# Attention and two mixtures of experts in one kernel: the order of small steps in three stages is changed

### What is the reference?

```python
x = x + tanh(g_xattn[0]) * L0_xattn(layernorm(x), ctx, ctx, mask, ...)     # attention 1
x = x + tanh(g_ffn[0])   * L0_ffn(layernorm(x), ...)                       # mixture 1
x = x + tanh(g_xattn[1]) * L1_xattn(layernorm(x), ctx, ctx)                # attention 2
x = x + tanh(g_ffn[1])   * L1_ffn(layernorm(x), ...)                       # mixture 2
# x, ctx: (8, 256, 256) float32

def L0_ffn(xt, ...):            # 15 experts, hidden 256, top 3
    shared = relu(xt @ sW1 + sb1) @ sW2 + sb2
    top_p, top_i = top_k(softmax(xt @ router_W + router_b), 3)
    return shared + sum of top_p * (relu(xt @ eW1[e] + eb1[e]) @ eW2[e] + eb2[e])

def L1_xattn(q, k, v):          # the order of rows doesn't change it: w = softmax(q k / 4) v
    ...

def L1_ffn(h, ...):             # 8 experts, hidden 1024, top 2
    normed = h * rsqrt(mean(h * h) + 1e-08) * norm_weight
    shared = maximum(normed @ sw1 + sb1, 0) @ sw2 + sb2
    scores, idx = top_k(sigmoid(normed @ router_w.T), 2)
    w = scores / (sum(scores) + 1e-06)
    return shared + sum of w * (maximum(normed @ ew1[e] + eb1[e], 0) @ ew2[e] + eb2[e])
```

### What was edited?

Attention 2: the context is turned ahead of x for the first batch; G tiles are fetched three batches ahead in place of two; the two low halves of mixture 2's shared weights are made by VectorE in its last two steps, and no longer by GpSimd; a batch's statistics for mixture 2 come directly after its x, its scaling and turning two steps later and its logits three.

Mixture 1: XG is fetched and turned by halves of 128 rows, each half with its own semaphores; VectorE copies the table columns ahead of the low parts of the hidden activations; TensorE does all three products of one hidden chunk before the next chunk.

Mixture 2: routing groups are tiles 0 to 11 and 12 to 15 in place of two groups of eight; its steps (pick, index, mark, weigh, rows) are set between and inside the shared blocks.

```diff
-GROUPS = (((0, 6), (6, 10), (10, 14), (14, 16)), ((0, 8), (8, 16)))
+GROUPS = (((0, 6), (6, 10), (10, 14), (14, 16)), ((0, 12), (12, 16)))
...
                 def into(src, r):
                     sp.wait_ge(r0["meta"], r + 1)
+                    sp.wait_ge(r0["xt0"], r + 1)
+                    sp.dma_start(XG[:, 0, :], src[0:P, :]).then_inc(r0["xg0"], 16)
                     sp.wait_ge(f0["xt"], r + 1)
-                    sp.dma_start(XG[:], tiles(src)).then_inc(f0["xg"], 16)
+                    sp.dma_start(XG[:, 1, :], src[P:BLK, :]).then_inc(r0["xg1"], 16)
...
-            fetch0(0)
-            fetch0(1)
+            for b in range(3):
+                fetch0(b)
             def att1(b, par):
-                if has(b, 2):
-                    fetch0(b + 2)
+                if has(b, 3):
+                    fetch0(b + 3)
...
+                send(m, f, 0, *GROUPS[1][0])
                 pool.wait_ge(r0["w1l"], M0.E + 1)
                 load_first1(pool, 2)
-                for h, (lo, hi) in enumerate(GROUPS[1]):
-                    send(m, f, h, lo, hi)
+                send(m, f, 1, *GROUPS[1][1])
...
             def att1(b, par):          # GpSimd
-                if has(b, -1):
-                    power_shift(2, f1, b - 1, 1 - par)
                 if has(b, 2):
                     power_shift(0, s1, b + 2, par)
+                power_shift(2, f1, b, par)
                 if has(b, -1):
                     power(3, f1["ve2"], f1["rstd2"], b - 1, 1 - par)
-                if b == 1:
-                    shared_low(0)
-                if b == B - 2:
-                    shared_low(1)
...
+                def turn_in(r):
+                    for i, (ready, done) in enumerate(((r0["xg0"], r0["xt0"]), (r0["xg1"], f["xt"]))):
+                        pe.wait_ge(ready, 16 * (r + 1))
+                        for c in range(C):
+                            mm = pe.transpose(pX[:, c, i * P:(i + 1) * P], XG[:, i, c * P:(c + 1) * P], ident[:])
+                        mm.then_inc(done, 1)
                 def one(q, r, par):
...
                     for hc in range(m.HC):
                         hidden(hc, (h1, l1), xgH, True, False)
-                    pe.wait_ge(f["xgL"], r + 1)
-                    for hc in range(m.HC):
+                        if hc == 0:
+                            pe.wait_ge(f["xgL"], r + 1)
                         hidden(hc, (h1,), xgL, False, True).then_inc(r0["h"], 1)
-                    pe.wait_ge(f["xg"], 16 * (r + 2))
-                    turn(pX, XG, f["xt"])
+                    turn_in(r + 1)
...
                 shared(0)              # TensorE, mixture 2
-                for b in (B - 2, B - 1):
-                    mix_turn(f, b)
-                    mix_logits(m, f, b)
+                mix_turn(f, B - 2)
+                mix_logits(m, f, B - 3)
+                pe.wait_ge(f["xa"], B - 1)
                 shared(1)
+                mix_turn(f, B - 1)
+                mix_logits(m, f, B - 2)
+                pe.wait_ge(f["xa"], B)
                 shared(2)
                 ranks(m, f, 0)
+                mix_logits(m, f, B - 1)
...
             def att1(b, par):          # TensorE
-                if has(b, -2):
-                    mix_turn(f1, b - 2)
+                if has(b, -3):
+                    mix_logits(M1, f1, b - 3)
                 pe.wait_ge(s1["eT"], b + 1)
...
                 project(pO, EXT, CTXS[:, par], s1["av"])
                 if has(b, -2):
-                    mix_logits(M1, f1, b - 2)
+                    mix_turn(f1, b - 2)
...
                 def expert(q, par, n): # VectorE, mixture 1
...
                     with dve.Fori(lo, hi) as r:
+                        meta_in(r + 1)
                         for hc in range(m.HC):
...
                 shared(0)              # VectorE, mixture 2
+                mix_logits(m, f, B - 3)
+                shared(1, [(pick, 0)])
                 mix_logits(m, f, B - 2)
+                index(0)
+                shared(2, [(mark, 0)])
+                weigh(0)
                 mix_logits(m, f, B - 1)
-                choose(0)
-                with dve.Fori(1, 3) as b:
-                    shared(b)
+                shared(3, [(rows, 0)])
+                pick(1)
+                index(1)
+                shared(4, [(mark, 1), (weigh, 1)])
                 first_low(1, 1)
-                rows(0)
-                choose(1)
-                with dve.Fori(3, 5) as b:
-                    shared(b)
-                rows(1)
+                shared(5, [(rows, 1)])
                 tables()
+                shared(6)
                 second_low(1, 1)
...
             def att1(b, par):          # VectorE
-                if has(b, -1):
-                    mix_stats(M1, f1, b - 1, 1 - par)
+                if b >= B - 2:
+                    shared_low(b - B + 2)
...
-                if has(b, -1):
-                    mix_mean_square(f1, b - 1, 1 - par)
+                if has(b, -2):
+                    mix_scale(f1, b - 2, par)
...
-                if has(b, -2):
-                    mix_logits(M1, f1, b - 2)
+                dve.wait_ge(s1["x"], NI * (b + 1))
+                mix_stats(M1, f1, b, par)
                 if has(b, -1):
-                    mix_scale(f1, b - 1, 1 - par)
-                dve.wait_ge(s1["x"], NI * (b + 1))
+                    mix_mean_square(f1, b - 1, 1 - par)
+                if has(b, -3):
+                    mix_logits(M1, f1, b - 3)
             unrolled(att1)
-            mix_stats(M1, f1, B - 1, 1)
+            mix_scale(f1, B - 2, 0)
```

More of the change, by code:

```diff
@@ L264, in program @@
         f0 = stage("mix0", MIX)
-        r0 = stage("ex0", "pad b2 w1h w1l w2h w2l h hT hL y yd meta carried moved0 moved1 g0 g1 sum")
+        r0 = stage("ex0", "xg0 xg1 xt0 pad b2 w1h w1l w2h w2l h hT hL y yd meta carried moved0 moved1 g0 g1 sum")
         f1 = stage("mix1", MIX + "yread hL pad room cw bw stored moved0 moved1 carried sq ve2 rstd2 xh")
@@ L609, in _ @@
             carry().then_inc(f0["xt"], 1)
+            carry(1).then_inc(r0["xt0"], 1)
             pool.wait_ge(f0["tables"], 1)
@@ L631, in _ @@
                 carry(6).then_inc(r0["carried"], 1)
-            def shared_low(k):
-                pool.wait_ge(f1["w2s"], 3)
-                pool.tensor_tensor(even[2 * k + 1][:], SHARED[1][k], even[2 * k][:].bitcast(F32), ALU.subtract).then_inc(f1["w2s"], 1)
             for b in range(2):
@@ L642, in att1 @@
             def att1(b, par):
-                if has(b, -1):
-                    power_shift(2, f1, b - 1, 1 - par)
                 if has(b, 2):
                     power_shift(0, s1, b + 2, par)
+                power_shift(2, f1, b, par)
                 if has(b, -1):
                     power(3, f1["ve2"], f1["rstd2"], b - 1, 1 - par)
-                if b == 1:
-                    shared_low(0)
-                if b == B - 2:
-                    shared_low(1)
             unrolled(att1)
-            power_shift(2, f1, B - 1, 1)
             power(3, f1["ve2"], f1["rstd2"], B - 1, 1)
@@ L707, in ranks @@
                 lo, hi = GROUPS[m.n][h]
-                if m.n == 1:
-                    pe.wait_ge(f["lg"], B)
-                elif h < 2:
+                if m.n == 0 and h < 2:
                     pe.wait_ge(f["lg"], 4 + 2 * h)
@@ L884, in blocks0 @@
                     shared(b)
-                pe.wait_ge(f["xg"], 16)
-                turn(pX, XG, f["xt"])
+                turn_in(0)
                 pe.wait_ge(f["tables"], 1)
@@ L1025, in att1 @@
                 if has(b, -2):
-                    mix_logits(M1, f1, b - 2)
+                    mix_turn(f1, b - 2)
             total = table(pe, SBI, M0.E, 0, M0.blocks)
             pe.wait_ge(r0["yd"], total + B)
+            c1(0, 0)
             x1(0, 0)
-            c1(0, 0)
             scores(0)
@@ L1257, in blocks, with exp_minus @@
                 act.copy(rest[:, 8 + m.n:9 + m.n], tg[:, 0:1]).then_inc(f["room"], 1)
[L1258 to L1263, removed]
+                def exp_minus(h):
+                    lo, hi = GROUPS[1][h]
+                    act.wait_ge(f["lg"], hi // NI)
+                    act.activation(PR[:, lo:hi, 0:m.W], LOG[:, lo:hi, 0:m.W], ACT.Exp, scale=-1.0).then_inc(f["er"], 1)
                 def first_high(q, par):
@@ L1274, in second_high @@
                     act.copy(WP[1][par][2][:], W2S[:]).then_inc(r0["w2h"], 1)
-                with act.Fori(1, 3) as g:
-                    shared(g)
+                shared(0)
+                mix_turned(f, B - 2)
+                exp_minus(0)
+                shared(1)
+                mix_turned(f, B - 1)
+                shared(2)
+                exp_minus(1)
                 first_high(1, 1)
@@ L1302, in _ @@
             blocks0()
-            for b in range(2):
-                x_normalise(s1, b, b)
+            ctx_turned(s1, 0, pK)
+            x_normalise(s1, 0, 0)
             x_turned(s1, 0)
-            ctx_turned(s1, 0, pK)
```

(71 more changed lines are left out.)

### What did one profiled run look like?

How to read it: one execution, slowest core, us unless ns; L and a number is a source line. 1 busy time by engine, 2 the same in 40 slices (tenths; PEclk the granted TensorE clock), 3 DMA queues, 4 the chain that set the end, 5 groups by cost and what they waited for, 6 DMA issues and landing times.

```text
span 826.4 us, 16594 instructions
## 1 busy us (share of the span) xinstructions
PE 664.8 (80%) x4685; PEld 612.7 (74%) x4686; DVE 470.2 (57%) x1353; ACT 425.6 (52%) x1002; POOL 333.2 (40%) x460
## 2 busy tenths in 40 slices
PE   4788976896677777706588689799899999969994
PEld 3677764785677766604477589799899999969994
DVE  1476955524655556534876554664565756655652
ACT  3365532245545455505656445455667756856662
POOL 2132266562445454521422400763243634533433
PEclk9999986899999999967878699999999999989997
DMA  6600122436644455562312020444544624573432
GB/s 186 213 27 13 29 87 87 164 136 196 197 141 163 135 186 169 142 210 64 110 53 64 10 112 27 145 145 151 153 92 108 155 45 91 119 227 52 98 52 25
DMA packets 66291, 94.62 MB, mean 114 GB/s; under 512 B 6871, under 2 KB 56653, under 8 KB 65997
## 3 DMA queue, kind: packets, MB, share of 16 engines
q0 software_dynamic: 17312, 42.87, 18.4%
q1 hardware_dynamic: 39693, 42.37, 17.1%
q10 hardware_dynamic: 9248, 8.92, 3.5%
HBM read 60.60 MB, written 33.54 MB: 114 GB/s over the span
## 4 chain that ended last, share of the span: by engine, by line
PE 47%; DVE 12%; DMA 11%; issue 9%; POOL 8%; ACT 6%; SPq 2%; ACTq 1%; DVEq 1%; POOLq 0%
PE YY L914 17%; PE bank L904 13%; DMA XG<-xr 6%; POOL xr L532 5%; PE bank L839 3%; PE YY L847 3%; PE bank L678 3%; PE bank L664 3%; PE YY L678 3%; PE bank L671 2%; DVE X L1692 2%; DMA G<-yt 1%; ACT hF L1176 1%; DVE st L1356 1%; DMA W1S<-in_L_ffn_ew 1%
## 5 line engine op out<-in xcount | busy, mean ns | idle before, releaser
L1228 ACT ACTIVATE hH<-bank,BCOL 128x256 fp32r<-128x256 f32 x216 | 109.3, 506 | 90.4 <-PE bank L904 70.1
L493 POOL TENSOR_TENSOR rest<-mhalf 128x1 f32<-128x1 f32 x119 | 48.4, 407 | 214.6 <-DVE Y L1786 116.8
L1710 DVE TENSOR_TENSOR hL<-hF,hH 128x256 fp32r<-128x256 f32 x216 | 88.8, 425 | 52.1 <-ACT hF L1228 50.4
L1228 ACT ACTIVATE hF<-bank,BCOL 128x256 f32<-128x256 f32 x216 | 110.4, 511 | 0.0
L532 POOL DMA_INDIRECT xr<-XNR,POSI x80 | 82.0, 1025 | 35.2 <-issue 23.5
L904 PE MATMUL bank<-xgH,even_w1h 128*128 128x256 f32 x288 | 82.0, 293 | 9.2 <-ACT hF L1228 8.8
L904 PE MATMUL bank<-xgH,even_w1l 128*128 128x256 f32 x288 | 80.0, 286 | 0.0
L597 POOL DMA_INDIRECT out_x<-Y,IDX x38 | 71.0, 1869 | 13.0 <-DVE Y L1786 8.4
L914 PE MATMUL YY<-even_w2h,hH 128*128 128x256 f32 x288 | 75.8, 288 | 0.0
L914 PE MATMUL YY<-even_w2l,hH 128*128 128x256 f32 x288 | 75.0, 285 | 0.0
L904 PE MATMUL bank<-xgL,even_w1h 128*128 128x256 f32 x288 | 73.5, 289 | 1.7 <-DVE xgL L1833 1.7
(11 more groups left out here) (256 smaller groups left out, 1896.6 us busy)
## 6 DMA issues: line engine op xcount, KB each, us to landing
XG<-xr SPq DMA_DIRECT2D x53, 272.0 KB, 2.8
W1S<-in_L_ffn_ew POOLq DMA_DIRECT2D x8, 1024.0 KB, 9.1
W2S<-in_L_ffn_ew POOLq DMA_DIRECT2D x8, 1024.0 KB, 6.6
xr<-PAD SPq DMA_DIRECT2D x23, 272.0 KB
G<-yt SPq DMA_DIRECT2D x24, 256.0 KB, 3.7
CTXS<-in_ctx SPq DMA_DIRECT2D x16, 256.0 KB, 2.7
W1S<-in_L_ffn_eW ACTq DMA_DIRECT2D x13, 256.0 KB, 2.7
W2S<-in_L_ffn_eW ACTq DMA_DIRECT2D x13, 256.0 KB, 3.2
```

What stands on the lines that cost most here:

```text
L493: return pool.tensor_tensor(rest[:, cell:cell + 1], mhalf[:, 0:1], mhalf[:, 0:1], ALU.add)
L1228: return act.activation(dst, pH[hc % m.hidden][:, 0:BLK], ACT.Relu, bias=cols(L + "sb1", q * m.HC + hc))
L1710: dve.tensor_tensor(hL[:, hc, :], hF[:, hc % m.hidden, :], hH[:, hc, :].bitcast(F32), ALU.subtract).then_inc(f["hL"], 1)
```

### How long did it take before?

| what | us |
|---|---|
| time, median of 3 runs (829.82 to 834.67) | 833.75 |
| the profiled execution | 828.0 |
| its span | 826.4 |
| mixture 1's routed blocks: first scatters of two blocks, 27 blocks apart (issued at 230.68 and 349.27) | 118.6 |
| a scatter to yt, from issue to landing, median from 240 to 340 us | 3.6 |
| TensorE's first product with low rows in mixture 2 starts at | 468.35 |
| TensorE busy from 347 to 472 us (of 125 us) | 74.4 |
| TensorE busy from 472 to 540 us (of 68 us) | 59.0 |
| TensorE busy from 600 to 700 us (of 100 us) | 99.3 |

### What was expected?

The prediction took three stages, each with its own limit: mixture 1's loop with GpSimd's scatter round close behind, attention 2's steps and tail, mixture 2's routing waits. 5 + 6 + 8 + 6 = 25 us gave 809 us, range 796 to 823.

### Faster or slower?

Run time went down by 3.4%.

The changed kernel took 803.36 us (median of 4 runs, 802.83 to 806.29), the kernel before 831.9 us beside it (829.82 to 834.67). The ratio is 0.9662, with a 95% interval of 0.962 to 0.9704: 28.5 us by the medians. The profiled executions have spans of 801.9 and 826.4 us, so the traces account for 24.5 us; the profiled execution of before was itself 3.9 us under its median.

The account below looks back on a forecast made before the run.

Parts of the forecast that it names:

- 5 us in mixture 1: Mixture 1's 32 routed blocks: fetching halves, early table columns and products by chunk save 5 us, not 30.
- 14 us in attention 2: Attention 2: 6 us from the steps of its value products and 8 us from the tail behind them.
- 6 us in mixture 2: Mixture 2: routing steps set singly between blocks save 6 us of TensorE's waits for a low part and turned rows.
- a bound of 4.25 us a block: Mixture 1, GpSimd's loop: scatter landing of 3.6 us plus 0.65 us of carry and issue limits a block to about 4.25 us.
- a pace of 4.39 us: Mixture 1's routed blocks before the change: 4.39 us a block, set against GpSimd's limit of about 4.25 us.
- the wait for rows would go: Mixture 1: TensorE's wait of about 1 us a block for rows goes through fetching halves and copying table columns first.
- products by chunk would start ScalarE sooner: Mixture 1's routed blocks: products by chunk start ScalarE some 0.7 us earlier.
- steps of 8.4: Attention 2's value products: earlier G tiles and low halves off GpSimd bring steps from 9.3 to near 8.4 us, saving 6 us.
- The tail, of which 8 us were to vanish: From 453.4 us to mixture 2's first products at 468.35 us: slow scaling, an engine round trip and a batch's turn go, 8 us.
- behind it the experts keep TensorE 99% busy and change nothing: Mixture 2's experts, behind the shared blocks: TensorE stays 99% busy there, so their time does not change.
- its way to a slower kernel: Late halves and VectorE cost mixture 1 1 us in each of 32 blocks, longer routing delays sends: 856 us; chance slower 0.03.

### Why was the prediction right in its sum and wrong in its shares?

The forecast was 809 us, 796 to 823, as a sum of 5 us in mixture 1, 14 us in attention 2 and 6 us in mixture 2, against a time before of 833.75 us. The changed kernel took 803.4 us against 831.9 us beside it, 28.5 us less. The traces put 12.7 us on mixture 1, 9.4 us on attention 2 and 3.2 us on mixture 2. The total came out near the forecast in part by luck: mixture 1's term was too small, mixture 2's was too large and attention 2's was divided wrongly, and these misses cancelled.

**The main cause of the measured gain** is that TensorE sat idle less inside three stages while its own work stayed nearly the same: its busy time is 664.8 and 667.6 us, so its idle time fell from 161.6 to 134.3 us. In mixture 1's routed blocks it fell by 18.7 us, in attention 2 and in mixture 2's shared blocks by about 6 us each, and in mixture 2's experts it rose by 4.2 us. The largest share is mixture 1's loop of routed blocks: with that part alone the kernel took 821.5 us against 831.2 us (ratio 0.9904, interval 0.9875 to 0.9933). Within it two orders of work count, and the fetch by halves does not: without the halves the kernel took 821.2 us.

**Mixture 1, forecast 5 us, measured 9.7 us alone and 12.7 us of stretch in the changed kernel's trace.** The step that failed is the sum of this term, in two of its sizes: the pace before and the floor. The prediction set a bound of 4.25 us a block, GpSimd's scatter round (a landing of 3.6 us and 0.65 us of carry and issue), against a pace of 4.39 us. That pace is 118.6 us divided by 27 blocks, but between the two scatters named for it, at 230.68 and 349.27 us, lie 24 blocks: the pace was 4.94 us. Between the same two blocks of the changed kernel (230.81 and 338.46 us) it is 4.49 us. With the right count the bound would have allowed about 22 us over 32 blocks (an estimate from 4.94 less 4.25), so its small yield came from the count. (Blocks that open a new expert are 5 to 7 us apart and lift the mean; the median distance went from 4.53 to 4.12 us.)

The bound itself did not hold either. Of these 24 distances 2 were under 4.25 us before, and 14 are in the changed kernel. Here are first scatters 3.62, 4.05 and 4.21 us apart, in its GpSimd timeline, start and duration, for four blocks:

```profile
244.68 0.98 POOL L624 DMA_INDIRECT yt<-Y,IDX  x1 [0.46 <-DMA yt<-Y,IDX]
...
248.30 0.98 POOL L624 DMA_INDIRECT yt<-Y,IDX  x1 [0.46 <-issue]
...
252.35 1.15 POOL L624 DMA_INDIRECT yt<-Y,IDX  x1 [0.46 <-DMA yt<-Y,IDX]
...
256.56 1.17 POOL L624 DMA_INDIRECT yt<-Y,IDX  x1 [0.46 <-DMA yt<-Y,IDX]
```

The landing of 3.6 us was a median, and not a least time; in the changed kernel its median was 3.3 us. That GpSimd's round would come to matter was right in kind. GpSimd waited for landings 10.7 us in 12 waits from 240 to 340 us, where it had waited 1.7 us, and in the chain that ended last the scatters to yt rose from 5.6% to 10.5% of this stretch:

```profile
240.38 3.50 DMA yt<-Y,IDX
...
244.68 2.82 DMA yt<-Y,IDX
```

The scatters hold the chain for a few blocks and not for all, and these two landed in less than the assumed 3.6 us.

The prediction was right that the wait for rows would go (16.3 us before, 0.8 us after, from 215 to 340 us) and that products by chunk would start ScalarE sooner (by 0.45 us in a block of the kernel with that edit alone, where 0.7 us were forecast). The copy of the table columns alone took 829.0 us (2.2 us less) and the products alone 825.4 us (7.1 us less than the 832.5 us beside it). In the traces of both the stretch shrank by 4.3 and 5.0 us, and by 9.95 us with both edits. By the medians the products are the larger of the two; by the stretches they are equal, and that is not settled.

That halves bring nothing fits the times of the fetches: in mixture 1 a whole fetch of 272 KB landed in a median of 2.9 us in the kernel without halves, a half of 136 KB in 2.4 us in a kernel with them. Half the bytes took off about a sixth. The Trainium skill, on the page DMA: Bandwidth & Descriptors, section Anatomy of one DMA — SWDGE (gpsimd) path, puts a fixed cost of about 2.0 us on a DMA issued from GpSimd, with a part by size on top; the fetches here come from another queue, and the trace agrees in kind, as most of a fetch does not shrink with its bytes.

**Attention 2, forecast 14 us, measured 9.4 us in the changed kernel's trace.** The same attention 2 was traced once more, in the kernel that only sends mixture 2's rows earlier: 93.1 us there against 96.6, so 12.9 us under the trace of before. So the size of 14 us is not clearly missed. The split into steps and tail was read from the wrong row. The prediction took the value product that ends at 453.4 us for the eighth; it is the seventh. The eighth starts at 459.69 us, as this part of the timeline of TensorE before shows:

```profile
458.79 1.12 PE L664 MATMUL bank<-ident,XNR 128*128 128x128 f32 x4 [4.07 <-DVE XNR L1389]
...
459.69 3.48 PE L678 MATMUL bank<-CTXS,EXT 128*128 128x256 f32 x8
```

So a step before was 10.7 us (388.27 to 463.17 us in seven), and not 9.3. It became 9.5 us in the changed kernel's trace and 8.9 us in the second one, 8.5 and 12.3 us for all seven, where 6 us were forecast down to steps of 8.4. The tail, of which 8 us were to vanish, was in truth 5.2 us and became 6.2 and 5.9 us. The start, up to the first value product, shrank from 25.9 to 24.0 and 24.6 us. What the prediction called the tail of 15 us held a whole step, and the slow scaling was in front of that step's value product, as the bracket of 4.07 us says.

The mechanism of the steps was right: with the G tiles fetched earlier and the low halves moved to VectorE, and no more, they lost 8.5 us, and the kernel took 824.3 us against 832.5 us. In that kernel and in the changed one no pair of scalings takes longer than 0.9 us, where two had taken 5.1 and 4.4 us before. How the 8.5 us divide between the G tiles and the low halves was not tried; the excess of the two slow pairs is 7.8 us (5.12 + 4.40 less twice 0.87) by the trace of before, and the one wait for a G tile inside the steps was 3.6 us.

The steps of 8.4 us were nearly reached, but not in every trace. From the fourth step on the changed kernel repeats at 10.3 to 10.5 us (context loads at 402.89, 413.35 and 423.65 us): each step holds a context load of 2.7 us, and scores that take 3.5 us at a granted clock of 0.53 to 0.55. In the second trace of the same code two such steps take 8.7 and 8.8 us, with scores of 1.97 us at a granted clock of 1.00:

```profile
413.97 2.64 DMA CTXS<-in_ctx
...
418.08 1.97 PE YY L669 x8
...
422.70 2.74 DMA CTXS<-in_ctx
```

So the lower clock costs 1.6 us a step, and at the full clock a step was 0.3 to 0.4 us above the forecast's 8.4. The prediction had no term for the clock.

**Mixture 2, forecast 6 us, measured 3.2 us as 9.3 us won and 6.1 us lost.** Setting the routing steps singly did more than forecast: TensorE's wait of 5.1 us went, and the granted clock of the shared blocks rose from 0.95 to 0.98. But the step "behind it the experts keep TensorE 99% busy and change nothing" failed. The 32 sends go out one after the other, 46.1 us from the first to the last (501.26 to 547.32 us), while the shared blocks in front of the experts now end 9 us sooner after the stage begins. The chain of the changed kernel there, start, duration, what:

```profile
546.00 1.02 POOL xr L534
547.32 2.43 DMA xr<-XNR,POSI
...
551.90 2.76 DMA XG<-xr
554.71 1.13 PE bank L655 x4
...
556.78 7.64 PE bank L898 x48
```

Before, the chain at this place ran through TensorE's products and the last store, and the last send, issued at 566.8 us, lay 13 us ahead of the last shared block's sum at 579.6 us. Now the last send is issued 1.7 us ahead of that sum at 549.0 us, and its rows are the last thing to arrive. With the first group's positions worked out one shared block sooner, nothing else changed, the last send goes out 12.3 us ahead of that sum, the experts take 247.9 us and the kernel took 798.5 us, 4.8 us less than 803.4 by the medians and 3 us by the ratios. Whether the first routing group of 12 tiles in place of 8 helps or costs here was not tried. That late sends could cost something stood in the prediction only as a part of its way to a slower kernel.

### What carries over to other kernels?

When several waits end close together in a loop, try the edits singly and together: here an early copy and a new order of products each brought half of the shorter stretch, and a third edit for the same wait brought nothing. Count the instances of a repeated row before a step time or a pace is taken from it, and check that the count fits the number of batches or blocks: here both counts were off, and both set a term. A wait on another engine that stands close bounds a loop by its least time and not by its median. Read the same code in a second trace before a difference is put down to an edit: attention 2 differed by 3.5 us. When a stage is made shorter, look at the serial queue that runs beside it and feeds the next stage: its start has to move forward as far as the stage's end does.

### What did the runs show of the hardware?

GpSimd and VectorE hold each other up in both directions. Before, VectorE's pair of scalings took 4.40 us beside GpSimd's subtraction of 4.51 us. After, GpSimd's power of 256 values took 2.81 us beside VectorE's subtraction, against 0.69 us alone. The timelines of GpSimd and VectorE before:

```profile
453.55 4.51 POOL L637 TENSOR_TENSOR even_w2l<-W2S,even_w2h 128x2048 fp32r<-128x2048 f32 x1
```

```profile
447.07 0.87 DVE L1389 SCALAR_TENSOR_TENSOR XNR<-XNR,rstd,row_L_ffn_norm_weight 128x256 f32<-128x256 f32 x2
...
454.33 4.40 DVE L1389 SCALAR_TENSOR_TENSOR XNR<-XNR,rstd,row_L_ffn_norm_weight 128x256 f32<-128x256 f32 x2
```

and after, VectorE's subtraction and GpSimd's power:

```profile
436.31 2.28 DVE L1840 TENSOR_TENSOR even_w2l<-W2S,even_w2h 128x2048 fp32r<-128x2048 f32 x1
```

```profile
436.33 2.81 POOL L512 TENSOR_TENSOR rstd<-ve,mhalf 128x2 f32<-128x2 f32 x1 [6.24 <-DVE ve L1369]
...
439.70 0.69 POOL L505 TENSOR_TENSOR rstd<-ve,mhalf 128x2 f32<-128x2 f32 x1
```

In both cases the engine that started second ends 0.67 and 0.55 us after the first has ended (458.73 after 458.06, and 439.14 after 438.59 us). The Trainium skill, on the page SBUF — State Buffer, section SBUF: two separate sides, says that the two share a port pair as an exclusive lock, which a VectorE operation with two SBUF inputs holds against a GpSimd operation that reads SBUF, for its whole duration. The traces agree. The same subtraction took 4.51 us on GpSimd and 2.28 us on VectorE, so by that rule the move also halves the time for which the other engine can be held up.

TensorE's scores in attention 2 took 1.97 us at a granted clock of 1.00 (378.8 to 380.7 us) and 3.56 us at 0.53 (396.6 to 400.1 us), near the 1.2 GHz level of the two, in the same kernel. Ahead of the slow scores TensorE had sat idle for 1.6 to 1.9 us for the context and then 0.33 us for ScalarE's copy of it. These idle times alone do not decide the clock: in the second trace of the same code TensorE had sat idle for 1.84 and 0.33 us, and for 1.69 and 0.33 us, ahead of scores that took 1.97 us at a granted clock of 1.00 (418.1 and 426.9 us). Why one trace kept the full clock there and the other did not stays open. An earlier load of the context was not tried.
